# One of four shared-expert batches moved behind the routed expert blocks, and the final sums cut into half batches

## The edit

The shared expert of batch 3 is computed after the last routed block, on TensorE, ScalarE and VectorE. The last sums, and the loads and stores around them, go by half batches (two tiles): 16 loads, 16 sums and 8 stores in the place of 8, 8 and 4. On VectorE the products of batch 3 stand ahead of all sums, and its two additions ahead of the sums of half batch 4.

```diff
--- before.py
+++ after.py
@@ -50,7 +50,7 @@
 
     x_v = x.rearrange("b (j p) d -> b p j d", p=P)
     ctx_v = ctx_in.rearrange("b (j p) d -> b p j d", p=P)
-    out_v = out.rearrange("b (j p) d -> b p j d", p=P)
+    out_v = out.rearrange("b (h j p) d -> (b h) p j d", p=P, h=2)
 
 
     q_dram = nc.dram_tensor("q_parts", (B, 3 * NG, DK, GH * S), BF16).ap()
@@ -282,7 +282,7 @@
         s_side = sem("s_side")
         s_first = sem("s_first")
         s_res = [sem(f"s_res{r}") for r in range(2)]
-        s_g = [sem(f"s_g{b}") for b in range(B)]
+        s_g = [sem(f"s_g{h}") for h in range(2 * B)]
         s_sum = sem("s_sum")
         s_fin = sem("s_fin")
         s_out = sem("s_out")
@@ -505,15 +505,15 @@
 
             sp.wait_ge(s_res[0], 16 * ((MAX_BLOCKS + 1) // 2))
             sp.wait_ge(s_res[1], 16 * (MAX_BLOCKS // 2))
-            for b in range(B):
+            for h in range(2 * B):
                 for k in range(TOP_K):
-                    sp.dma_start(gath[:, k, TB * b:TB * b + TB, :],
-                                 res_dram[T * k:T * k + T, :].rearrange("(p j) d -> p j d", p=P)[:, TB * b:TB * b + TB, :]
-                                 ).then_inc(s_g[b], 16)
-            for b in range(B):
-                sp.wait_ge(s_fin, b + 1)
-                sp.dma_start(out_v[b], xres[:, TB * b:TB * b + TB, :]).then_inc(s_out, 16)
-            sp.wait_ge(s_out, 16 * B)
+                    sp.dma_start(gath[:, k, 2 * h:2 * h + 2, :],
+                                 res_dram[T * k:T * k + T, :].rearrange("(p j) d -> p j d", p=P)[:, 2 * h:2 * h + 2, :]
+                                 ).then_inc(s_g[h], 16)
+            for h in range(2 * B):
+                sp.wait_ge(s_fin, h + 1)
+                sp.dma_start(out_v[h], xres[:, 2 * h:2 * h + 2, :]).then_inc(s_out, 16)
+            sp.wait_ge(s_out, 16 * 2 * B)
 
 
         @block.gpsimd
@@ -729,7 +729,7 @@
             sh_first(1, 2)
             sh_silu(1, 1)
             sh_silu(1, 2)
-            for b in range(2, B):
+            for b in range(2, B - 1):
                 shared(b)
 
             def x_evac(n, par):
@@ -767,6 +767,8 @@
                     x_evac(n + 2, n % 2)
                 if n + 1 < MAX_BLOCKS:
                     h_make(n + 1, 1 - n % 2)
+            act.wait_ge(s_z, MAX_BLOCKS)
+            shared(B - 1)
 
         @block.vector
         def _(dve):
@@ -1180,17 +1182,17 @@
             dve.tensor_copy(fill[:, :], cum[:, NT, :]).then_inc(s_fill, 1)
             sh_product(2, 0)
             block_table()
-            for b in range(1, B):
+            for b in range(1, B - 1):
                 for half in range(2):
                     sh_add(b, half)
-                if b + 1 < B:
+                if b + 2 < B:
                     for ch in range(1, FC):
                         sh_product(b + 1, ch)
-                if b + 2 < B:
+                if b + 3 < B:
                     sh_product(b + 2, 0)
             dve.wait_ge(s_up1, FC * SB)
             link(dve.memset(e_hT[96:128, :, FC - 1, :], 1.0))
-            dve.wait_ge(s_h1, FC * B)
+            dve.wait_ge(s_h1, FC * (B - 1))
             A3 = c[0]
 
 
@@ -1247,11 +1249,18 @@
                 if n + 2 < MAX_BLOCKS:
                     side(n + 2, (n + 2) % 4)
 
-            for b in range(B):
-                js = slice(TB * b, TB * b + TB)
-                dve.wait_ge(s_g[b], 16 * TOP_K)
+            dve.wait_ge(s_h, 2 + MAX_BLOCKS)
+            for ch in range(FC):
+                sh_product(B - 1, ch)
+
+            for h in range(2 * B):
+                if h == B:
+                    for half in range(2):
+                        sh_add(B - 1, half)
+                js = slice(2 * h, 2 * h + 2)
+                dve.wait_ge(s_g[h], 16 * TOP_K)
                 dve.tensor_tensor(xres[:, js, :], xres[:, js, :], gath[:, 0, js, :], ALU.add).then_inc(s_sum, 1)
-                dve.wait_ge(s_sum, b + 1)
+                dve.wait_ge(s_sum, h + 1)
                 dve.tensor_tensor(xres[:, js, :], xres[:, js, :], gath[:, 1, js, :], ALU.add).then_inc(s_fin, 1)
 
 
@@ -1495,17 +1504,17 @@
             counts(1, NT - TB, NT)
             pe.wait_ge(s_cntc, 2)
             sh_down(1)
-            for b in range(2, B):
+            for b in range(2, B - 1):
                 for c in range(1, FC):
                     sh_up(b, c)
-                if b + 1 < B:
+                if b + 2 < B:
                     sh_up(b + 1, 0)
-                    sh_down(b)
+                sh_down(b)
 
             pe.wait_ge(s_ew, 16 * (3 * E + 4))
             pe.wait_ge(s_blk, 1)
             pe.wait_ge(s_gl, 2)
-            pe.wait_ge(s_z1, FC * B - 1)
+            pe.wait_ge(s_z1, FC * (B - 1))
 
             def expert_of(n):
                 return pe.value_load(blk[0:1, bass.ds(n, 1)], min_val=0, max_val=E - 1)
@@ -1558,17 +1567,22 @@
                 down(n, par, expert_of(n))
 
             x_transpose(0, 0, 0)
-            sh_down(B - 1)
             x_transpose(1, 1, 0)
             ex_first = expert_of(0)
-            pe.wait_ge(s_z1, FC * B)
             up(0, 0, 0, ex_first)
             up(0, 0, 1, ex_first)
-            pe.wait_ge(s_y1, 1 + 2 * B)
+            pe.wait_ge(s_y1, 1 + 2 * (B - 1))
             NP = (MAX_BLOCKS - 2) // 2 * 2
             pairs(pe, NP, step)
             for n in range(NP, MAX_BLOCKS):
                 step(n, n % 2, n // 2)
+
+            pe.wait_ge(s_xbe, 1 + MAX_BLOCKS)
+            pe.wait_ge(s_upc, 2 + MAX_BLOCKS)
+            for c in range(FC):
+                sh_up(B - 1, c)
+            pe.wait_ge(s_oe, 2 + MAX_BLOCKS)
+            sh_down(B - 1)
 
 
 # ---- launch: one core
```

## The program it belongs to

```python
# x: (4, 512, 256); 8 experts of width 352, two chosen per token
x = x + attention(layernorm(x), ctx, ctx)      # 16 heads of 16
n = layernorm(x)
scores = softmax(n @ gate_w.T)
_, idx = top_k(scores + gate_b, 2)
h = silu((n @ w1[e] + b1[e]) * (n @ w3[e] + b3[e]))     # routed experts e
y = sum over the two chosen e of scores[e] * (h @ w2[e] + b2[e])
z = silu((n @ sw1 + sb1) * (n @ sw3 + sb3)) @ sw2 + sb2 # shared expert, every token
out = x + y + z
```

## Where the time went without the edit

| | |
|---|---|
| time, median of 3 runs | 569.43 us (569.42 to 572.45) |
| the profiled execution's own time, span | 567.44 us, 565.7 us |
| busy share of the span | TensorE 89%, VectorE 72%, ScalarE 40%, GpSimd 21% |
| shared expert, one chunk: ScalarE Identity, VectorE product, ScalarE Silu | 0.69, 0.75, 0.63 us |
| shared expert, one half batch added to `xres` on VectorE | 0.69 us |
| one sum over a batch of a result table (128x1024) | 1.22 us |
| loads of the result tables, 8 of 512 KB | first issued at 546.40 us |

### One profiled run, no edit

One profiled execution on the slowest core, in us unless ns is written; L12 is line 12 of the kernel. 1 busy time (PEld: TensorE's weight loads), 2 busy tenths in 40 slices (PEclk: granted clock), 3 DMA queues, 4 the chain that ended last, 5 costly groups with the idle time before them and its releaser, 6 DMA issues. The chain is left out here.

```text
span 565.7 us, 9491 instructions
## 1 busy us (share of the span) xinstructions
PE 502.6 (89%) x2297; PEld 261.0 (46%) x2298; DVE 405.3 (72%) x973; ACT 228.4 (40%) x477; POOL 120.3 (21%) x134
## 2 busy tenths in 40 slices
PE   5688478999999999999998999979999999999930
PEld 2444212222332233223345555557777777777720
DVE  5888899899989988998545947235655656556516
ACT  2233104767656666675641342122332332332310
POOL 2133570001100100000000077602222222222210
PEclk9889858999999999999989999999999999999975
DMA  7569820234322222220005994312122122122139
GB/s 254 159 204 254 224 100 2 67 84 93 87 68 67 67 65 65 65 67 1 2 2 187 388 343 157 120 39 57 57 61 70 56 65 66 56 71 60 48 122 351
DMA packets 45804, 61.78 MB, mean 109 GB/s; under 512 B 9225, under 2 KB 38898, under 8 KB 45778
## 3 DMA queue, kind: packets, MB, share of 16 engines
q1 hardware_dynamic: 42370, 52.09, 32.5%
q0 software_dynamic: 3408, 9.38, 4.4%
HBM read 41.56 MB, written 19.76 MB: 108 GB/s over the span
## 5 line engine op out<-in xcount | busy, mean ns | idle before, releaser
L672 ACT ACTIVATE arena<-ps 128x512 f32<-128x512 f32 x256 | 135.4, 601 | 101.4 <-PE ps L1408 100.2
L884 DVE TENSOR_REDUCE nmax<-ps 128x1 f32<-128x512 f32 x256 | 161.3, 672 | 14.3 <-PE ps L1331 14.0
L1331 PE MATMUL ps<-arena 112*128 112x512 bf16 x256 | 101.3, 403 | 9.6 <-DVE nmax L884 8.6
L1526 PE MATMUL ps<-arena,work 128*128 x312 | 105.3, 461 | 0.0
L1408 PE MATMUL ps<-arena 114*128 114x512 bf16 x256 | 96.7, 388 | 3.7 <-ACT arena L672 2.5
L1355 PE MATMUL ps<-arena 128*32 128x512 f32 x512 | 69.1, 611 | 1.0 <-DVE tA L906 1.0
L612 POOL DMA_INDIRECT results<-work,token x39 | 37.4, 959 | 142.0 <-DVE work L1227 142.0
L1526 PEld LDWEIGHTS ps<-arena,work 128*128 128x128 f32 x312 | 54.7, 190 | 20.9 <-issue 2.5
L1408 PEld LDWEIGHTS ps<-arena 114*128 114x128 bf16 x256 | 24.7, 98 | 81.8 <-ACT arena L672 49.5
L1543 PE MATMUL ps<-arena,work 128*128 (+1 forms) x234 | 57.0, 379 | 0.7 <-ACT work L751 0.7
L1543 PEld LDWEIGHTS ps<-arena,work 128*128 128x128 f32 (+1 forms) x234 | 44.5, 190 | 13.1 <-issue 1.0
(11 more groups left out here) (158 smaller groups left out, 549.9 us busy)
## 6 DMA issues: line engine op xcount, KB each, us to landing
arena<-q_parts SPq DMA_DIRECT2D x32, 192.0 KB, 3.8
arena<-k_parts SPq DMA_DIRECT2D x32, 192.0 KB, 4.0
arena<-in_L_ffn_w SPq DMA_DIRECT2D x16, 352.0 KB
work<-slot_rows SPq DMA_DIRECT2D x39, 130.0 KB, 2.2
arena<-results SPq DMA_DIRECT2D x8, 512.0 KB, 7.0
arena<-in_L_ffn_b SPq DMA_DIRECT2D x2, 1408.0 KB
xres<-in_x SPq DMA_DIRECT2D x4, 512.0 KB, 7.8
work<-in_ctx SPq DMA_DIRECT2D x4, 512.0 KB, 6.9
```

The lines of the kernel that those rows point to most:

```text
L672: act.activation(probs[:, GH * (t % 2) + j, :], ps[:, BS2 + S2_BANK[n], :], ACT.Exp).then_inc(s_exp, 1)
L884: dve.tensor_reduce(nmax[:, par, u:u + 1], ps[:, BR + bank, :], AX_X, ALU.max, negate=True).then_inc(s_rc, 1)
L1331: pe.matmul(ps[:, BR + bank, :], q_st[0:SR, slot_, j, P * c:P * c + P], k_st[0:SR, slot_, j, :], start=True, stop=True).then_inc(s_rp, 1)
L1526: ins = pe.matmul(ps[:, 1 + 2 * par + half, 0:F], xbT[:, par, k, :], w13_sb[:, ex, k, F * half:F * half + F], start=(k == 0), stop=(k == K ...
```

## Measured

Run time went up by 0.6%.

The changed kernel took 572.27 us (median of 22 runs, 569.52 to 575.73), the kernel before 568.9 us (22 runs, 566.12 to 572.45). The ratio is 1.006 with a 95% interval of 1.0037 to 1.0082: slower by 3.4 us, with 2.1 to 4.7 us in the interval. The profiled execution took 570.59 us, its span is 568.7 us.

A forecast was written before the change was run, and what follows sets the result against it. The prediction took the scatter on GpSimd to bound the head and VectorE's products, then sums, the tail. A tail loss of 4.6 us less a head gain of 1.9 us made 2.7 us slower: 572.1 us, range 569.6 to 574.4.

The forecast's parts named there:

- The gain at the head: Ahead of the expert blocks: 4.4 us saved less 2.5 us lost to the clock, about 1.9 us gained.
- the down products that leave the path: Last shared batch's down products ahead of the first expert product, 5.43 us; without them it starts about 4.4 us sooner.
- block 0 at half clock: First expert block, after TensorE stands still for 10 us: 4 to 6 us of work at half clock, 2.5 us lost.
- the long idle wait: TensorE done near 359.6 us, then still for 10 us until the first rows; clock falls within about 3 us of idleness.
- The loss at the tail: After the last expert block: last sum 5.2 us later, last store gives back about 0.6 us, costing 4.6 us.
- sixteen half sums and two additions: VectorE's work behind the moved batch's products at the end: about 0.65 us per sum, 0.69 per addition, close to 12 us.

## Looking back

### Why the prediction was right

The forecast was 572.1 us and slower, from a gain ahead of the expert blocks and a larger loss at the end. The measured time is 572.27 us, against 568.9 us before (ratio 1.006, 1.0037 to 1.0082). That the time came within 0.2 us is luck: the forecast added 2.7 us to a median of 3 runs, 569.43 us, which the 22 runs put 0.5 us lower, and the difference measured was 3.4 us. The forecast also gave a change within 0.5% and a slowdown beyond it the same chance, 0.47 each, and the measured 0.6% lies just beyond. What held is the account of the two places, each to about half a microsecond in the profiles.

**Main cause.** The last shared batch now stands on the path to the end. TensorE needs 10.46 us of up products, 2.26 us of waiting for the activation and 5.43 us of down products behind the last block, and VectorE's program has the batch's third product ahead of the first of the final sums. It started them 8.5 us behind the first load of the result tables, where it had started them 5.1 us behind it, and then worked for 13.0 us with 0.32 us of pause. The last sum ended 24.0 us behind the last block instead of 19.1; the smaller last store gave 0.9 us back. That is 4.0 us. With the batch moved and all pieces left whole, the tail was 4.3 us longer than before and the kernel slower by 0.4% (1.0005 to 1.0078), while half-size pieces without the move left the time where it was (ratio 1.0006, 0.9979 to 1.0033). Those two intervals overlap, but their tails do not come near each other (4.3 and 0.9 us longer than before). So the move makes the loss at the tail.

How much of the 4.9 us comes from VectorE's order can be read from another kernel. With the sums of two half batches put ahead of the batch's third product, the batch's additions placed later, and the pause ahead of the down products bridged, the last sum ended 21.5 us behind the last block. So 2.5 us went with VectorE's order and 2.4 us stayed. In that kernel VectorE waited only 0.32 us for the last down products, so its own work and TensorE's chain end almost together, and the 2.4 us are not split further.

**The gain at the head: right, forecast at 1.9 us, measured at 2.3.** The prediction had 4.4 us for the down products that leave the path, less 2.5 us for block 0 at half clock. From the first rows' load to block 0's first down product it took 14.9 us before and 12.6 us after. With extra products in the wait and at the row transposes the clock stayed up, and it took 10.6 us. So 4.3 us were to be had, and the clock took 2.0 of them. In two other profiles with the changed kernel's code at this place it took 13.1 us, so there the clock took 2.5.

**Why the clock falls there.** The moved products had filled a wait that the scatter on GpSimd sets, and the clock was still up behind them in the profile of the kernel before. Without them TensorE was idle for 8.39 us (the forecast had 10; the down products ahead of the wait ran at the lower clock themselves, 7.14 us instead of 5.46), the granted clock went to 0.50 (1.2 GHz), and block 0's up products took 5.39 us, against 3.81 us where the clock was held up. The Trainium skill, in "TensorE: Matmul & The Clock Gate", section "What's actually happening", says that the gate looks at activity on a schedule of its own that does not start with the kernel. By that, one and the same pause would cost the clock in one execution and not in the next. The traces agree: the down products behind a pause of 2.2 us took 5.43 us in the profile of the kernel before and 7.11 us, from the same code, in that of the kernel with half-size pieces.

**A step that was too simple.** The prediction took the long idle wait as the whole cause of the low clock. With that wait filled but the small pauses around the row transposes left (0.30, 0.57 and 0.68 us), the clock held until the rows came and then fell for about 3 us all the same; the head was 12.2 us. With these filled too it stayed up, though a pause of 1.22 us ahead of the rows was left. One profile of each does not show that the small pauses were the reason, since the same code kept or lost the clock in different executions elsewhere. Leaving the wait idle lost 2.0 to 2.5 us in three profiles, and filling it alone was not enough to win them in that profile.

**The loss at the tail: right in kind, forecast at 4.6 us, measured at 4.0.** The last sum was forecast 5.2 us later and came 4.9 us later; the last store was forecast to give back 0.6 us and gave 0.9. The prediction named VectorE's sixteen half sums and two additions as the length. That held: behind the third product VectorE was busy all but 0.32 us until the last sum. With four of the sixteen half sums put ahead of the third product and the additions placed later, the last sum ended 23.2 us behind the last block, and 21.5 us with the pause ahead of the down products bridged. Then TensorE's chain of 18.2 us is left, with an addition and four half sums behind it, and VectorE's work fills the same time to within 0.32 us.

**The sum and the timed difference.** The two stretches make 4.0 - 2.3 = 1.7 us, while the timed medians differ by 3.4 us and the interval reaches down to 2.1. The prediction's 2.7 us lies between. The missing part is not explained. It can be clock loss that comes only in some executions: behind the new pause of 2.3 us in the tail the down products took 5.43 us in the profile of the changed kernel, and 7.00 us in that of the kernel with four half sums put ahead of the third product. The executions of the changed kernel spread from 569.5 to 575.7 us, 10 of them up to 571.2 and 12 from 572.2, and the profiled one, at 570.59, is of the faster ten; nothing but the span and mean clock is known of the others. The twelve had mean granted clocks of 0.939 to 0.948, the ten 0.945 to 0.951. That points to the clock and does not show it.

The stretches of one execution also miss the timed difference in other kernels. The one with four half sums ahead of the third product comes out 1.5 us slower than before by its stretches (1.8 us gained at the head, 3.3 lost at the tail), and its runs were 0.9 us faster (ratio 0.9985, 0.9951 to 1.0019). The kernel before with half-size pieces alone comes out 2.6 us slower, and its runs were 0.3 us slower (1.0006, 0.9979 to 1.0033). So the stretches show where and why time is gained and lost, and the size of the whole is only as sure as the timed interval, 2.1 to 4.7 us.

### What to carry to other kernels

Before work is moved out of a wait into another one, ask of both places which engine's queue it joins: in the new place the work was under the loads of the tables as far as TensorE went, but on VectorE its products stood in front of the sums, and the sums that had run under those same loads came behind it. Work that seems only to fill a wait can be what keeps TensorE's clock up, and its removal is then paid for in the first products behind the wait (here 5.39 us for twelve of them, and 3.81 with the clock held up). Halving the last transfers gave nothing where the DMA engines were already fully busy to the end (ratio 1.0006).

### What the runs showed of the hardware

The granted clock can fall around pauses much shorter than a long wait. Behind a pause of 2.2 us between dense products it fell in four of eight profiles for batch 2's or batch 3's down products ahead of the blocks (7.11 to 7.14 us instead of 5.43 to 5.46), and once in the tail (7.00). It also fell in a stretch of two short transposes with pauses of 0.30, 0.57 and 0.68 us, while in another profile it held through a pause of 1.22 us and transposes with extra products behind them. Code that is the same in every kernel here reached the first rows' load at 366.3 to 372.6 us of the span, so a difference of 2 us between two whole profiles says little. Stretches measured from a common event repeat better: the expert blocks took 160.95 to 161.10 us in all eight, and the tail to the last sum 24.0 us in the three profiles that share its code.

In the tail of the kernel with half-size pieces the DMA engines' busy share was 1.04 to 1.06 at 376 to 389 GB/s. The Trainium skill, in "DMA: Bandwidth & Descriptors", section "Where 436 GB/s comes from", has 435 GB/s as the ceiling of the ports. The Trainium skill's same section has the memory side binding at about 358 GB/s for transfers between HBM and SBUF. The rows lie below the first figure and above the second, with one core running, so here the second did not bind. Slices of half a microsecond of the kernel before read up to 445 GB/s. With 16 loads of 256 KB instead of 8 of 512 KB the time from the first load to the end went from 19.3 to 20.2 us.
